# Side products of a fused transformer and mixture kernel made full height and 256 wide, style moved into the prologue, and a reordered first expert

### What does this kernel compute?

```python
# L0: rotate pairs of features by theta and phi
x = stack([x0*ct + x1*st, -x0*st + x1*ct, x2*cp + x3*sp, -x2*sp + x3*cp])
# L1: adapter, one of 16 experts by domain_id (A = 32)
hidden = gelu(x @ down_W.T + down_b)
hidden = where(valid, hidden @ expert_W[idx].T + expert_b[idx], hidden) + domain_emb[idx]
x = layer_norm(hidden @ up_W.T + up_b + x)
# L2: attention with 16 heads of 8, and a feed-forward net
scale, shift = split(silu(sin_emb(timestep)) @ W_ada + b_ada)
h = layer_norm(x) * (1 + scale) + shift
q, k, v = h @ Wq + bq, h @ Wk + bk, h @ Wv + bv
x = h + softmax(q @ k.T / sqrt(8) + attention_bias, masked) @ v @ Wo + bo
x = x + gelu2((layer_norm(x) * g2 + beta2) @ W1 + b1) @ W2 + b2
# L3: style from subject_ids, then a mixture of 8 experts, two of them per token
hyp = relu(subj_emb[subject_ids] @ hyp_w1 + hyp_b1) @ hyp_w2 + hyp_b2
gamma, beta = split(relu(hyp @ sty_w1 + sty_b1) @ sty_w2 + sty_b2)
h = instance_norm(layer_norm(x)) * (softplus(gamma) + 1e-8) + beta
gates = top2(softmax(h @ router_w))
out = x + sum_e gates[e] * (relu(h @ exp_w1[e] + exp_b1[e]) @ exp_w2[e] + exp_b2[e])
```

### Which lines change?

Five things change. Products with few rows are taken over more rows or columns: the adapter's and the style's stationary operands are read 128 columns wide and 80 rows high, their unused parts are zero or not read later, and the adapter's hidden values and down weights get full-height tiles. The narrow moving operands (`wide`) are repeated 128 times by a stride of zero, so that 256 columns stream instead of 2. The style products and their evictions start in the prologue. The first expert writes its high parts ahead of the low part, into a bank that a product over zeros has started, with the second item's output projection and the first router between the two. The step lists of all engines are reordered, and there are 24 filler products, where there were 29.

```diff
+WIDE = 128
-        hid = sb("hid", [NB * BLOCK, S])
+        hid = sb("hid", [128, NB, S])
+        def wide(narrow):
+            rows = narrow.shape[0]
+            return narrow.unsqueeze(1).to_broadcast([rows, WIDE, NB])
+        def spread(bank, half):
+            return bank[:, half * 256:half * 256 + WIDE * NB].rearrange("p (r b) -> p r b", b=NB)
...
@@ GpSimd's list
             constants()
             identity()
+            masked()
             inverse_root(0, 0)
-            masked()
             inverse_root(1, 0)
             inverse_root(0, 1)
+            biases()
             inverse_root(1, 1)
+            weights2_low(0)
             weights1_low(0)
-            weights2_low(0)
-            biases()
...
@@ ScalarE's list
             time_sines()
+            subject_out()
             time_silu()
             tables("natural_log_exp_and_others")
-            subject_out()
+            style_first_out()
+            style_second_out()
             queries(0, 0)
-            values(0)
             queries(0, 1)
             queries(0, 2)
             queries(0, 3)
+            values(0)
+            style_third_out()
             exps(0)
-            style_first_out()
+            style_values()
             exps(1)
             turned_high(0)
-            style_second_out()
             exps(2)
+            queries(1, 0)
             turned_high(1)
-            style_third_out()
             exps(3)
-            style_values()
             turned_high(2)
-            queries(1, 0)
+            queries(1, 1)
             turned_high(3)
-            queries(1, 1)
+            exps(4)
             style_exp()
+            values(1)
+            style_log()
             queries(1, 2)
+            turned_high(4)
+            context_turned(0)
             queries(1, 3)
-            style_log()
-            values(1)
+            exps(5)
             tables("exp_and_others")
-            context_turned(0)
-            exps(4)
-            exps(5)
-            turned_high(4)
             ff_in(0)
...
@@ TensorE
-                pe.matmul(STY[0:SE, 0:NB], sml("subj", NSUB), onehot_s[:, :], start=True, stop=True).then_inc(p_sty, 1)
+                pe.matmul(spread(STY, 0), sml("subj", SML_ROWS, 0, 128), wide(onehot_s[:, :]), start=True, stop=True).then_inc(p_sty, 1)
-                pe.matmul(P[0][b * BLOCK:b * BLOCK + A, 0:S], down_t[:, b, :], x_sb[:, b * S:(b + 1) * S], start=True, stop=True
+                pe.matmul(DOWN[b], down_t[:, b, :], x_sb[:, b * S:(b + 1) * S], start=True, stop=True
-                pe.matmul(STY[:, 16:16 + NB], sml("hyp_w1", SE), sty[0][0:SE, :], start=True, stop=True).then_inc(p_sty, 1)
+                pe.matmul(spread(STY, 1), sml("hyp_w1", SML_ROWS), wide(sty[0][0:SML_ROWS, :]), start=True, stop=True).then_inc(p_sty, 1)
-                    ins = pe.matmul(ADA[:, j * NB:(j + 1) * NB], mat("W_ada", j * D, D), emb[:, :], start=True, stop=True)
+                    ins = pe.matmul(spread(ADA, j), mat("W_ada", j * D, D), wide(emb[:, :]), start=True, stop=True)
...
+            def expert_up_high(n):
+                b, e = divmod(n, E)
+                bank = up_bank(n)
+                pe.wait_ge(s_max, STEPS * 2)
+                pe.matmul(bank[:, :], idle[:, 0:128], idle[:, :], start=True, stop=False)
+                pe.wait_ge(s_hT, b + 1)
...
+                for c in range(FC):
+                    col = slice(c * 128, (c + 1) * 128)
+                    pe.matmul(bank[:, col], high(w_sb[:, e, col]), high(hT[:, b, :]), start=False, stop=False)
+                    pe.matmul(bank[:, col], w1_low[:, e, col], high(hT[:, b, :]), start=False, stop=False)
+            def expert_up_low(n):
+                b, e = divmod(n, E)
+                pe.wait_ge(s_hTl, b + 1)
+                for c in range(FC):
+                    col = slice(c * 128, (c + 1) * 128)
+                    ins = pe.matmul(up_bank(n)[:, col], high(w_sb[:, e, col]), hT_low[:, b, :], start=False, stop=(c == FC - 1))
+                ins.then_inc(s_eu, 1)
...
@@ TensorE's list
-            filler(P[3][:, :], 12)
+            filler(P[3][:, :], 11)
             adapter_chosen()
             adapter_bias()
             adapter_down(0)
+            filler(P[3][:, :], 1)
             adapter_up()
             adapter_turn(0)
             adapter_down(1)
             adapter_out(0)
+            subject()
+            filler(P[3][:, :], 3)
             adapter_turn(1)
-            filler(P[3][:, :], 1)
+            masks(0)
             adapter_out(1)
-            filler(P[3][:, :], 2)
-            subject()
-            filler(P[3][:, :], 1)
+            masks(1)
             embedding_products()
-            filler(P[3][:, :], 1)
-            masks(0)
-            filler(P[3][:, :], 2)
+            style_first()
             turn_normed(0)
-            filler(P[3][:, :], 3)
+            masks(2)
+            style_second()
             project_k(0)
             project_q(0)
             project_v(0)
-            masks(1)
-            masks(2)
+            style_third()
             scores(0)
             scores(1)
-            style_first()
+            style_products()
+            turn_normed(1)
             scores(2)
             masks(3)
-            turn_normed(1)
             transposes(0)
-            style_second()
             scores(3)
...
+            pe.wait_ge(s_max, STEPS * 2)
+            filler(P[0][:, :], 2)
             ff_down(0, 0)
             ff_down(0, 1)
-            pe.wait_ge(s_max, STEPS * 2)
+            context(4)
+            transposes(7)
+            context(5)
             filler(P[0][:, :], 1)
-            transposes(7)
-            context(4)
-            context(5)
+            context(6)
+            turn_style(0)
             ff_bias(1)
             filler(P[0][:, :], 1)
-            turn_style(0)
-            context(6)
             context(7)
             filler(P[0][:, :], 4)
             turn_context(1)
             filler(P[0][:, :], 1)
             attended_start(1)
+            expert_up_high(0)
             attended(1)
-            expert_up(0)
+            router(0)
+            expert_up_low(0)
             expert_up(1)
             expert_up(2)
             turn_ff(1)
             expert_up(3)
             ff_up(1, 0)
-            router(0)
             ff_up(1, 1)
...
@@ VectorE
+                dve.memset(hid[:, :, :], 0.0).then_inc(p_ones, 1)
+                dve.memset(wsel[:, :, :], 0.0).then_inc(p_wsel0, 1)
+                dve.memset(down_t[:, :, :], 0.0).then_inc(p_zero_t, 1)
...
```

More of the change, by code:

```diff
@@ L113, in build @@
         picked = sb("picked", [128, 4, NB, A])
[L114 to L115 removed]
+        onehot_e, onehot_v = sb("onehot_e", [SML_ROWS, NB]), sb("onehot_v", [SML_ROWS, NB])
+        onehot_s = sb("onehot_s", [SML_ROWS, NB])
         passed = sb("passed", [A, NB, A])
[L117 removed]
+        wsel = sb("wsel", [SML_ROWS, NB, BLOCK])
         wcomb = sb("wcomb", [NB * BLOCK, D])
[L119 removed]
+        down_s, down_t = sb("down_s", [128, NB, A]), sb("down_t", [128, NB, 128])
         turn_s, turn = sb("turn_s", [128, NB, D]), sb("turn", [128, NB, D])
@@ L223, in build @@
         s_w = [sem(f"s_w{e}") for e in range(E)]
-        p_idle, p_ones, p_zero, p_vones, p_half, p_eps, p_bf, p_mask, p_pick = [
-            sem(n) for n in ("p_idle", "p_ones", "p_zero", "p_vones", "p_half", "p_eps", "p_bf", "p_mask", "p_pick")]
+        p_idle, p_ones, p_zero, p_zero_t, p_sty0, p_vones, p_half, p_eps, p_bf, p_mask, p_pick = [
+            sem(n) for n in ("p_idle", "p_ones", "p_zero", "p_zero_t", "p_sty0", "p_vones", "p_half", "p_eps", "p_bf", "p_mask", "p_pick")]
         p_idf, p_a, p_t, p_idc, p_valid, p_oh4, p_hot_e, p_hots, p_invalid, p_hot_s, p_picked, p_passed = [
@@ L295, in constants @@
                 pool.memset(st[:, :, :, 8:9], D * LN_EPS).then_inc(p_eps, 1)
+                for n in (0, 3):
+                    pool.memset(sty[n][:, :], 0.0).then_inc(p_sty0, 1)
                 pool.memset(q_g[:, :, :, :], 0.0).then_inc(p_zero, 1)
@@ L362, in _ @@
             identity()
+            masked()
             inverse_root(0, 0)
-            masked()
             inverse_root(1, 0)
             inverse_root(0, 1)
+            biases()
             inverse_root(1, 1)
+            weights2_low(0)
             weights1_low(0)
-            weights2_low(0)
-            biases()
+            weights1_low(1)
             weights2_low(1)
-            weights1_low(1)
             weights1_low(2)
             weights2_low(2)
+            weights2_low(3)
             style_scales()
+            inverse_root(2, 0)
             weights1_low(3)
-            weights2_low(3)
-            inverse_root(2, 0)
+            weights1_low(4)
             weights2_low(4)
-            weights1_low(4)
             weights1_low(5)
             weights2_low(5)
+            inverse_root(3, 0)
             weights1_low(6)
-            inverse_root(3, 0)
-            weights1_low(7)
```

(162 more changed lines are left out.)

53 lines of the change are left out of this document (27 added, 26 removed).

### What did one profiled run look like?

The page is one execution under the profiler, slowest core; times in us unless marked ns, Lnnn a source line. Parts: engine busy times, 40 slices in busy tenths (PEclk is TensorE's granted clock), DMA queues, the critical chain, the costliest instruction groups (busy, mean ns, idle before and its releaser), DMA issues. The chain is left out here.

```text
span 71.1 us, 2061 instructions; the slowest of 8 cores (68.8 to 71.1 us)
## 1 busy us (share of the span) xinstructions
PE 63.7 (90%) x694; PEld 47.9 (67%) x694; DVE 50.7 (71%) x222; ACT 46.7 (66%) x142; POOL 37.6 (53%) x58
## 2 busy tenths in 40 slices
PE   3999899999999998699999999999999999999800
PEld 1334455354668853457966599989989999999700
DVE  3149989787898558669889930699999926878700
ACT  0604589165999999999970257699964997864000
POOL 7110037308988998999978835057280744350000
PEclk9999999999999999999999999999999999999998
DMA  0979999999999999400000000000000000100010
GB/s 0 203 134 246 265 307 297 355 332 329 332 294 305 348 325 362 198 14 0 9 5 0 0 0 0 9 0 0 0 5 9 0 0 9 37 0 0 0 44 2
DMA packets 3082, 8.49 MB, mean 119 GB/s; under 512 B 480, under 2 KB 1456, under 8 KB 2816
## 3 DMA queue, kind: packets, MB, share of 16 engines
q1 hardware_dynamic: 2832, 8.02, 36.6%
q10 hardware_dynamic: 240, 0.34, 2.0%
HBM read 8.23 MB, written 0.13 MB: 117 GB/s over the span
## 5 line engine op out<-in xcount | busy, mean ns | idle before, releaser
L518 ACT ACTIVATE hide<-bank,vec_sb 128x128 f32<-128x128 f32 x64 | 17.6, 391 | 4.9 <-PE bank L826 4.8
L359 POOL TENSOR_TENSOR hide_low<-hide 128x512 bf16<-128x512 f32 x8 | 8.9, 1112 | 10.4 <-ACT hide L518 9.4
L855 PE MATMUL bank<-w_sb,hide 128*128 128x128 bf16 x64 | 11.7, 219 | 0.0
L857 PE MATMUL bank<-w_sb,hide_low 128*128 128x128 bf16 x64 | 11.7, 219 | 0.0
L856 PE MATMUL bank<-w_low,hide 128*128 128x128 bf16 x64 | 11.6, 217 | 0.0
L824 PE MATMUL bank<-hT,w_sb 128*128 128x128 bf16 x64 | 11.4, 218 | 0.2
L825 PE MATMUL bank<-hT,w_low 128*128 128x128 bf16 x64 | 11.4, 218 | 0.0
L826 PE MATMUL bank<-hT_low,w_sb 128*128 128x128 bf16 x64 | 11.3, 217 | 0.0
L597 PE MATMUL bank<-idle 128*128 128x512 bf16 x29 | 10.3, 471 | 1.2 <-DVE idle L987 1.2
L478 ACT ACTIVATE probs<-negs,negmax 128x128 f32<-128x128 f32 x32 | 10.1, 392 | 0.8 <-DVE negmax L1200 0.8
L343 POOL TENSOR_TENSOR rstd<-mv,neghalf 128x1 f32<-128x1 f32 x8 | 4.4, 555 | 10.2 <-DVE mv L1157 10.2
(11 more groups left out here) (197 smaller groups left out, 154.5 us busy)
## 6 DMA issues: line engine op xcount, KB each, us to landing
w_sb<-in_experts SPq DMA_DIRECT2D x8, 512.0 KB, 17.3
bias_sb<-in_bias SPq DMA_DIRECT2D x2, 1024.0 KB, 11.7
mat_sb<-in_mats SPq DMA_DIRECT2D x1, 516.0 KB, 15.4
mat_sb<-in_mats SPq DMA_DIRECT2D x1, 256.0 KB, 5.5
mat_sb<-in_mats ACTq DMA_DIRECT2D x1, 240.0 KB, 3.9
sml_sb<-in_smls SPq DMA_DIRECT2D x1, 203.1 KB, 7.5
mat_sb<-in_mats SPq DMA_DIRECT2D x1, 192.0 KB, 6.0
mat_sb<-in_mats SPq DMA_DIRECT2D x1, 160.0 KB, 6.4
```

The source lines that it names most:

```text
L359: pool.tensor_tensor(hide_low[:, slot, :], hide[:, slot, :], high(hide[:, slot, :]), ALU.subtract).then_inc(s_hl_pool, 1)
L518: ins = act.activation(hide[:, slot, col], up_bank(n)[:, col], ACT.Relu, bias=vec("exp_b1", e * FC + c, 1))
L855: pe.matmul(down_bank(n), high(hide[:, slot, tok]), high(w2), start=False, stop=False)
L857: ins = pe.matmul(down_bank(n), hide_low[:, slot, tok], high(w2), start=False, stop=(c == FC - 1))
```

### How fast was the old version?

| | us |
|---|---|
| median of 3 runs | 73.18 (72.95 to 73.24) |
| the profiled execution | 72.92 |
| its span, slowest core | 71.1 (cores 68.8 to 71.1) |

### Did it help?

Run time went down by 1.3%.

| | before | after |
|---|---|---|
| median, us (20 executions each) | 72.92 (72.65 to 73.29) | 72.16 (71.69 to 74.97) |
| ratio of undisturbed executions | | 0.9872 (95% interval 0.9853 to 0.9892) |
| profiled execution, us | 72.92 | 71.93 |
| spans of the cores, us | 68.8 to 71.1 | 69.5 to 70.1 |

The ratio is worth 0.93 us (1.28% of 72.92). The slower end of the right column comes from five executions of 73.0 us and more, each with one or two cores at a lowered clock, which the ratio leaves out. The slowest core became 1.0 us shorter, yet the fastest became 0.7 us longer: something that struck only some cores has gone, and the rest got slower.

What follows compares the result with a forecast made beforehand. ScalarE's order and TensorE's own work were taken to count. Behind the first projections +0.1, -0.5, +0.75 and -1.0 gave -0.65 us, with perhaps 0.1 more saved at the handover; forecast 72.6 us, range 71.7 to 73.6.

Steps and rivals of the forecast that it cites:

- the sum behind it: Behind the first projections: side products +0.1, mask products -0.5, fillers and zero product +0.75, hole -1.0; together -0.65 us.
- the hole of 1.0 us ahead of the first output projection closes, -1.0: Ahead of the first output projection: evicting the turned context before ScalarE's table load should end TensorE's wait, -1.0 us.
- Eight side products 256 wide, +1.8 us of TensorE's time, and +0.8 net with fewer fillers: TensorE, mostly prologue: widening +1.8 us, fillers from 29 to 24 -1.2, product over zeros +0.25; net 0.8 us more work.
- The clock is full already, so the wider products win nothing there: TensorE's granted clock: already full, so making the side products wider was claimed to gain nothing through it.
- High parts of the first expert ahead of its low part, -0.1 at the handover: At the first expert's handover: writing high parts before low ones saves perhaps 0.1 us, as the last fillers stay.
- TensorE nearly back to back from the start of the experts on: From the start of the experts on: TensorE idle for only 0.14 of 13.4 us, no wait above a few tenths.

### Why the prediction had the direction and not the cause

The forecast was 72.6 us, 0.6 faster than the 73.18 of three runs. Against the 72.92 us of 20 executions it left a gain of 0.3, and 0.93 was measured. The direction was right by luck: the sum behind it gave TensorE 0.65 us less, and TensorE's last product came 0.5 us later.

- **Main cause, not in the prediction.** The kernel became faster because its last store lands sooner. On three of the eight cores of the kernel before, a 16 KiB load of instructions began at 68.1 to 68.2 us, 0.2 to 0.3 us ahead of the store's first piece; one sixteenth of the store waited until it was over, and the wait for the store was 2.6 to 2.8 us instead of 1.2. In the changed kernel no load fell there. The prediction counted nothing behind TensorE's last product, 3.9 us on the slowest core, though the page before already had spans of 68.8 and 71.1 us for the same work. In the profiles of the two kernels the last product of the slowest core moved from 67.26 to 67.75 us and its span from 71.1 to 70.1: +0.5 for TensorE, -1.5 behind it. Behind the last product a span went on for 3.8 to 3.9 us on those three cores, for 2.3 to 2.5 on the other thirteen of both kernels, and for 0.8 once the last store was left out. With that store left out of both kernels the order turned round: the one before took 69.95 us and the changed one 70.66. So the rest of the changed kernel is 0.6 to 0.7 us slower, near the 0.5 of TensorE's last product, and the store costs 2.8 us before and 1.2 after.
- **How firm that is.** In the six profiles of kernels that have a last store, 48 cores in all, the 8 whose load overlapped the store had 1.2 to 1.6 us between its first and last piece, and the other 40 had 0.34 to 0.43. One execution of the kernel before, without a trace, had no core above 70.2 us and took 71.95, as the changed kernel does.
- **Why the load moved.** In the profiles the last load of a core comes either early or late. The early ones begin up to 0.6 us ahead of TensorE's last product and miss the store in both kernels. The late ones are what changed. In the kernel before they begin 0.9 to 1.1 us behind the last product, just ahead of the store's first piece, and they did so on four cores with the store left out as well. In the changed kernel they begin 1.0 to 1.1 us behind the end of the whole span, with the store and without it. Taking four fillers (8 TensorE instructions) out of the kernel before was enough to move its late loads behind the end too. The change itself has 4 products fewer, thus also 8 instructions. So what helped is most likely a side effect of the instruction count. It is not settled: 32 more instructions in the kernel before left the loads where they were, and 8 more in the changed kernel, which restores the old count, put all eight ahead of the last product's end. What decides on which cores the load comes early or late stays open.
- **The step that failed: the hole of 1.0 us ahead of the first output projection closes, -1.0.** The wait did fall from 1.0 to 0.4 us, but the projection did not start earlier: 29.15 us in core 5 before, 29.30 in core 1 after, with the first scores at 15.38 and 15.44. The prediction saw that the eviction of its operand got ahead of a table load (1.28 us). It overlooked that the fifth attention step's exponentials (1.3 us) and high part (0.6 us) moved ahead of the same eviction, which then started at 28.87 us instead of 28.73, and that the context was turned later (28.23 instead of 27.59 us). From the first scores to the projection TensorE's idle time fell from 1.18 us to 1.08, by 0.1 instead of 1.0; from there to the last product it rose from 0.44 to 0.84.
- **Eight side products 256 wide, +1.8 us of TensorE's time, and +0.8 net with fewer fillers.** The price of one was sized well, 0.44 us against the estimate of 0.48. From the first adapter product on, TensorE's busy time rose from 58.8 us in core 5 before to 59.3 in core 1 after. In time the width costs nothing: with the products narrow again, the two cores that kept the clock took 61.4 us from first adapter product to last, as with wide ones. The prologue, which the prediction left out of its sum, grew by 0.3 us up to the first scores.
- **The clock is full already, so the wider products win nothing there.** True of the kernel before, false of the changed order. With narrow products that order had the half clock for 3.4 us or more on six of eight cores, five of them behind these products, and took 73.74 us. The width does not explain the gain over the kernel before, which had the full clock too; it keeps the new order from losing 2.1%. That the seven fillers which left the prologue had held the clock before is likely, but no run puts them back.
- **High parts of the first expert ahead of its low part, -0.1 at the handover.** From the second item's context turned to the second expert unit, TensorE took 1.97 us on every core instead of 2.10, so this step held. It is small beside the rest: from the first scores to the second router product the kernels differ by +0.1 us, and the last stretch added 0.3. In all, TensorE's list grew from 60.8 to 61.4 us.
- **TensorE nearly back to back from the start of the experts on.** The row read for this starts at 54.0 us, while the first expert's products stand at 40.8. From 40.1 to 54.0 us TensorE was idle for another 0.39 us. This changed nothing in the outcome.

The Trainium skill, "DMA: Bandwidth & Descriptors", section "Queues, rings and completion order", says that each DMA engine takes turns between its queues packet by packet. The trace agrees: one sixteenth of the store stands still from 68.5 to 69.6 us, until the one packet of the load (68.19 to 69.60) is over, while the others pass.

### What carries over to other kernels?

Compare the end of TensorE's list and the end of the span separately, on every core: here one moved by +0.5 us and the other by -1.0, and the time of the slowest core alone would have credited the schedule. When some cores of the same program are over a microsecond longer, look at the wait for the last store and at the instruction queue beside it before pricing anything else. A wait that vanishes is a gain only if the instruction behind it starts earlier, and a filler or a wide side product may be what holds the clock, so take one out and read the granted clock before calling it waste.

### What did the runs show of the hardware?

- In the two kernels the last 16 KiB instruction load of a core takes 0.9 to 1.4 us as one packet, and holds up one sixteenth of a 64 KB store that meets it: landing 3.1 us after issue instead of 1.5.
- 8 instructions fewer on TensorE moved the late loads of the kernel before from 1.0 us behind its last product to 1.7 to 1.8 us behind the end of the span; 32 more left them 1.0 us behind the last product.
- 0.9 us with 0.12 us of work on TensorE at 38.4 us was followed by 3.4 us at half clock on six of eight cores (61.9 to 62.6 us from the first adapter product to the last instead of 60.7 to 60.9), while the hole of 1.0 us at 28.2 us in the kernel before left the clock full.
- With the eight side products 2 columns wide in the new order, TensorE worked for 2.19 us from 12.1 to 15.5 us in core 3 and then had the half clock; with 256 columns it worked for 3.32 us in core 7 and kept the full clock. Cores 2 and 5 with the narrow products kept it too, with 2.55 and 2.24 us of work.
